# Layer 1 finishes its column pairs one by one, and layer 2 adds the relu to the masked fifth of s_j

## The chip, the cores and the metric

The kernel runs on the 8 cores of one Trainium2 chip, one graph of the batch on each core; the cores exchange nothing. The time is the device time in microseconds (us) of the slowest core. Engines: TensorE (PE) for matrix products and transposes, VectorE (DVE), ScalarE (ACT), GpSimd (POOL), SyncE (SP) for DMA.

## The reference

Four graph layers follow each other on x (1024 nodes, 128 features per graph), each as `x = x + layer(relu(layernorm(x)), adj)`. The change touches the second and the third of them, called layer 1 and layer 2:

```python
# layer 1: mean over the neighbours, two weights, leaky relu
counts = mask.sum(axis=1)
pooled = jnp.einsum('boi,bod->bid', mask, nodes)
pooled = jnp.where(counts[..., None] > 0, pooled / jnp.maximum(counts, 1.0)[..., None], 0)
updated = nodes @ B + pooled @ W
return jax.nn.leaky_relu(updated, negative_slope=0.1)

# layer 2: attention by two vectors
Wh = jnp.einsum('bnd,de->bne', h, W)
s_i = Wh @ a_src
s_j = Wh @ a_dst
e = jax.nn.leaky_relu(s_i[:, :, None] + s_j[:, None, :], negative_slope=0.2)
e = jnp.where(adj == 0, -jnp.inf, e)
attention = jax.nn.softmax(e, axis=-1)
h_prime = jnp.einsum('bij,bjd->bid', attention, Wh)
```

Layer 0 is attention with a score chosen by edge type, layer 3 attention with a bilinear score.

## The kernel before, in words

A core holds its graph as 8 row tiles of 128 nodes. Every engine walks one list of events, `order`, which is written out by hand (`order_of`) and, for the attention layers, made by `tile_loop` from the steps in `LOOPS`; each engine issues, in the order of the list, the instructions of the events that concern it, and the engines meet by semaphores alone. So the place of an event in the list sets its place in the queue of each engine that takes part in it.

Between two layers x is normalised in the groups of `GROUPS`: for layer 2 these are rows 0 to 3 (g0), 4 and 5 (g1), 6 and 7 (g2). `stats` (VectorE, L1007 to L1019) makes mean and variance, `rstd` (GpSimd, L482, L489) the inverse deviation and the bias, `norm` (ScalarE L826 and L823, VectorE L1031) the normalised rows `hn`, `fill turn_h` transposes them on TensorE (L641), and `empty turn_h` takes them from PSUM as a high half (ScalarE, L850) and a low half (VectorE, L1046). `warm` events (L574) are products of the identity into a bank that nobody reads; each waits for the statistics of a group.

Layer 1: `proj` makes two products of each row pair, of which one (`hw`) is summed over neighbours. `pool` steps are these sums on TensorE (L681, L683): one step for each of four column pairs and each half of the rows, 16 matmuls a step; k = 0 takes rows 0 to 3, k = 1 rows 4 to 7. A column pair is complete after both of its steps. Then `degree` (VectorE, L1075, L1077) makes the inverse count. Columns 0 to 3 are finished by `update` on VectorE (L1084), `leaky` on VectorE (L1092) and `x_add` on GpSimd (L505); columns 4 to 7 by one `degree` of four columns, `mean` on ScalarE (L834), two `own` on GpSimd (L510), `leaky` and `x_add` on VectorE (L1092, L1099). `witness` events (L1224) gather on VectorE whether an edge type above 1 occurs.

Layer 2: `s_j` fills make s_j along the rows in PSUM, ScalarE copies them out (L875); `wh` fills make Wh and, as column 128, s_i times 4 (`whv`, L871). For tile t, `z` = s_j + minus (the mask, -1e37 where there is no edge) is made by VectorE for tiles 0 (in two parts, L1150) and 1 (L1152), by GpSimd for tiles 2 to 7 (L547). ScalarE takes relu(4 z + 4 s_i) from z (L904), VectorE adds 0.2 of z to it and finds the row's maximum in the same instruction (L1158), and makes the bias (L955). ScalarE's exp (L918), TensorE's 8 transposes (L752), the copies out of PSUM (VectorE L1194, ScalarE L928) and 16 product passes (L771) follow, and VectorE adds the quotient to x (L1214). In the list the tiles overlap as in `LOOPS["2"]`: relu of tile t, exp of tile t-1, transposes of tile t-1 ahead of the products of tile t-2.

## Time and profile before

| | us |
|---|---|
| median of 3 runs (159.67 to 160.3) | 160.21 |
| the profiled execution, its time | 159.48 |
| the profiled execution, span of its slowest core (core 4) | 157.6 |
| spans of the 8 cores | 155.8 to 157.6 |
| busy on core 4: TensorE / its weight loads / VectorE / ScalarE / GpSimd | 136.3 / 110.7 / 123.5 / 104.7 / 64.0 |

Times in rows are us from the start of the span unless marked ns. A row of a timeline is: start, duration, engine, line, operation, output and inputs with shape and type, count, and in brackets how long the engine stood idle before it and whom it waited for. L12 is line 12 of the kernel. Names of engines in rows are those in the section on the chip. Layer 0 ends near 60, layer 1 near 79, layer 2 near 115.

### The profile page before, as it was taken

To read this page: it belongs to the slowest core of one execution; us is meant where nothing else is said; L and a number is where in the kernel's file an instruction comes from. 1 tells how busy PE (TensorE), PEld (TensorE's weight loads), DVE (VectorE), ACT (ScalarE), POOL (GpSimd) and SP (SyncE) were. 2 spreads that over 40 slices of the span, in tenths; PEclk is the share of its full clock that TensorE was granted. 3 is DMA by queue.
4 is the path that set the end of the run, shared out by engine and by line. 5 is a ranking of instruction groups with operands and counts; after the bars stand their busy time and mean duration, and the time that the engine had idled before them with its cause. 6 is when DMAs were issued, how large, how long until landed. Compare 5 with 4: busy or idle time off the path is not lost.

```text
span 157.6 us, 3509 instructions; the slowest of 8 cores (155.8 to 157.6 us)
## 1 busy us (share of the span) xinstructions
PE 136.3 (87%) x1273; PEld 110.7 (70%) x1273; DVE 123.5 (78%) x355; ACT 104.7 (66%) x199; POOL 64.0 (41%) x78
## 2 busy tenths in 40 slices
PE   6989798999979899899969679999997679999780
PEld 6865374658737688689957669999972357777770
DVE  1868888998899996687777777899589889888850
ACT  3166669775767675710188999994766698887720
POOL 1695605994000032701840899300456075552000
PEclk9999999999999999999999969999999999999998
DMA  5789990000000000000000000000000000002021
GB/s 133 158 157 125 153 153 9 0 4 0 2 0 4 0 0 4 4 0 4 0 0 4 0 0 0 4 0 4 0 0 4 0 0 0 4 0 67 0 56 25
DMA packets 3748, 4.26 MB, mean 27 GB/s; under 512 B 272, under 2 KB 2448, under 8 KB 3728
## 3 DMA queue, kind: packets, MB, share of 16 engines
q0 software_dynamic: 1152, 2.10, 9.4%
q1 hardware_dynamic: 2576, 1.90, 4.8%
q8 instruction: 11, 0.18, 0.5%
q14 instruction: 9, 0.07, 0.2%
HBM read 5.57 MB, written 0.52 MB: 39 GB/s over the span
## 4 chain that ended last, share of the span: by engine, by line
PE 56%; DVE 18%; ACT 10%; issue 8%; POOL 3%; DMA 2%; ACTq 0%; DVEq 0%; POOLq 0%
PE turned L752 10%; PE out_ps L771 8%; PE scores L433 7%; PE scores L435 6%; PE scores L434 6%; PE out_ps L433 3%; PE out_ps L435 2%; PE out_ps L434 2%; DVE scores L1124 2%; DMA xs<-in_x 2%; DVE pT L1200 2%; POOL rstd L482 2%; DVE stats L1007 2%; DVE src_lo L1059 2%; PE scores L681 2%
## 5 line engine op out<-in xcount | busy, mean ns | idle before, releaser
L752 PE MATMUL turned<-ident,probs 128*128 128x128 f32 x192 | 26.3, 281 | 4.4 <-ACT probs L918 3.3
L918 ACT ACTIVATE probs<-z,exp_bias 128x1024 f32<-128x1024 f32 x24 | 27.6, 1153 | 3.2 <-DVE exp_bias L955 3.1
L752 PEld LDWEIGHTS turned<-ident,probs 128*128 128x128 f32 x192 | 21.9, 145 | 7.5 <-ACT probs L918 6.5
L482 POOL TENSOR_TENSOR rstd<-var_eps,minus_half 128x2 f32<-128x2 f32 (+1 forms) x11 | 9.8, 887 | 38.7 <-DVE minus_mean L1014 38.6
L1200 DVE TENSOR_TENSOR pT<-turned,pT 128x512 f16<-128x512 f32 x32 | 20.5, 683 | 3.6 <-ACT pT L934 3.5
L934 ACT ACTIVATE pT<-turned 128x512 f16<-128x512 f32 x32 | 17.4, 600 | 5.0 <-PE turned L752 5.0
L433 PE MATMUL out_ps<-val_hi,pT 128*128 128x128 f16 x112 | 19.5, 219 | 0.5 <-DVE xs L1214 0.5
L435 PE MATMUL out_ps<-val_hi,pT 128*128 128x128 f16 x112 | 19.5, 219 | 0.0
L434 PE MATMUL out_ps<-val_lo,pT 128*128 128x128 f16 x112 | 19.5, 219 | 0.0
L574 PE MATMUL out_ps<-ident 128*128 128x128 f32 x108 | 15.5, 308 | 1.6 <-POOL ident L472 1.6
L574 PEld LDWEIGHTS out_ps<-ident 128*128 128x128 f32 x108 | 14.8, 222 | 1.8 <-POOL ident L472 1.6
L884 ACT ACTIVATE probs<-scores 128x512 f32<-128x512 f32 x16 | 9.6, 600 | 9.2 <-DVE scores L1124 9.0
L553 POOL TENSOR_TENSOR z<-z,minus 128x1024 f32<-128x1024 f32 x5 | 10.7, 2133 | 11.2 <-ACT z L911 11.2
L826 ACT ACTIVATE hn<-xs,norm_bias,rstd 128x128 f32<-128x128 f32 x21 | 9.0, 487 | 9.3 <-POOL norm_bias L489 9.2
L547 POOL TENSOR_TENSOR z<-s_j,minus 128x1024 f32<-128x1024 f32 x6 | 12.6, 2137 | 6.2 <-ACT whv L871 6.2
L433 PE MATMUL scores<-dst_hi,src_hi 128*128 128x512 f16 x32 | 12.1, 379 | 2.9 <-DVE top L965 1.5
L771 PE MATMUL out_ps<-whv,pT 128*128 128x128 f32 x112 | 14.1, 281 | 0.0
L1124 DVE COPY_PREDICATED scores<-code,scores 128x512 f32<-128x512 int16 x16 | 11.0, 688 | 3.5 <-PE scores L435 3.3
L771 PEld LDWEIGHTS out_ps<-whv,pT 128*128 128x128 f32 x112 | 13.7, 199 | 0.0
L435 PE MATMUL scores<-dst_hi,src_lo 128*128 128x512 f16 x32 | 12.1, 379 | 0.0
L434 PE MATMUL scores<-dst_lo,src_hi 128*128 128x512 f16 x32 | 12.1, 379 | 0.0
L433 PEld LDWEIGHTS out_ps<-val_hi,pT 128*128 128x128 f16 x112 | 10.9, 98 | 1.4 <-issue 0.7
(242 smaller groups left out, 345.8 us busy)
## 6 DMA issues: line engine op xcount, KB each, us to landing
code<-in_adj POOLq DMA_DIRECT2D x8, 256.0 KB, 9.0
xs<-in_x SPq DMA_DIRECT2D x2, 256.0 KB, 3.4
w_later<-in_later SPq DMA_DIRECT2D x1, 384.0 KB, 7.2
w_early<-in_early SPq DMA_DIRECT2D x1, 256.0 KB, 6.1
out_x<-xs SPq DMA_DIRECT2D x1, 256.0 KB, 2.5
w_early<-in_early SPq DMA_DIRECT2D x1, 195.5 KB, 6.5
out_x<-xs SPq DMA_DIRECT2D x1, 128.0 KB, 3.6
out_x<-xs SPq DMA_DIRECT2D x2, 64.0 KB, 2.8
```

What stands on the lines that cost most here:

```text
L433: nc.tensor.matmul(psum, lhs[0], rhs[0], start=start, stop=False)
L434: nc.tensor.matmul(psum, lhs[0], rhs[1], start=False, stop=False)
L435: return nc.tensor.matmul(psum, lhs[1], rhs[0], start=False, stop=stop)
L482: ins = nc.gpsimd.tensor_tensor(rstd[:, b:e], var_eps[:, b:e], minus_half[:, b:e], ALU.pow)
L547: nc.gpsimd.tensor_tensor(z[:, g % Z, :], s_j[:, :], minus[:, t, :], ALU.add).then_inc(z_ready, 1)
L574: nc.tensor.matmul(bank[:, 0:P], ident[:, :], ident[:, :], start=True, stop=True)
L752: mm = nc.tensor.transpose(turned[:, hf, j * P:(j + 1) * P], probs[:, g % 2, c * P:(c + 1) * P], ident[:, :])
L771: mm = nc.tensor.matmul(to, pT_whole(g)[:, c, :], whv[:, c, 0:D], start=c == 0, stop=c == R - 1)
L918: nc.scalar.activation(probs[:, g % 2, :], z[:, g % Z, :], ACT.Exp, bias=exp_bias[:, g % 2:g % 2 + 1], accum_out=row_sum[:, g % 4:g % 4 + ...
L934: nc.scalar.activation(pT_hi[:, g % 2, 4 * hf:4 * hf + 4, :], turned[:, hf, :].rearrange("p (j i) -> p j i", i=P), ACT.Copy).then_inc(pT_h ...
L1124: nc.vector.copy_predicated(base, mask, scores[:, 2 * hf + 1, :]).then_inc(picked, 1)
L1200: nc.vector.tensor_tensor(pT_lo[:, g % 2, 4 * hf:4 * hf + 4, :], turned[:, hf, :].rearrange("p (j i) -> p j i", i=P), pT_hi[:, g % 2, 4 * ...
```

## The change

In layer 1 `turn_h` of the last row pair goes ahead of the first pool step, and the pool steps interleave: the second steps of column pairs 0 and 1 come before the first steps of pairs 2 and 3, so that the pairs are completed one after the other. `x_add` of columns 0 to 3 moves from GpSimd to VectorE. Of columns 4 to 7, pair 4-5 keeps `mean` on ScalarE and `own` on GpSimd; pair 6-7 gets `degree` and `update` on VectorE, placed behind the statistics of g0. One warm event of 8 is gone, one of 5 has 6 and stands behind the transposes of g0. Group 0's low half is taken before VectorE's share of g2's norm, group 1 is normalised after the high half of g0, and the s_j and wh fills alternate; the last `wh` copy moves behind the first exp.

In layer 2, the reference's s_j comes out scaled by 0.2 and s_i by 0.8; ScalarE makes relu(4 s_j + s_i') directly from s_j, in one instruction for every tile, and no longer from the masked z; VectorE adds this relu to z with factor 1.0. The add of minus for tile 1 on VectorE follows the reduction of tile 0. The reduction now waits for z, the relu does not.

```diff
-    order += [pool0[0]] + norm(1, *g2) + [("fill",) + t3, pool0[1], ("empty",) + p2, ("empty",) + t3, ("fill",) + p3]
-    order += seen[0:2] + pool0[2:] + [("empty",) + p3] + seen[2:4] + pool1
+    order += norm(1, *g2) + [("fill",) + t3, pool0[0], ("empty",) + p2, ("empty",) + t3, ("fill",) + p3, pool0[1]]
+    order += seen[0:2] + [("empty",) + p3] + seen[2:4] + [pool1[0], pool1[1], pool0[2], pool1[2], pool0[3], pool1[3]]
...
-    order += [("degree", 0, 2), ("update", 0, 2), ("degree", 2, 4), ("update", 2, 4), ("leaky", 0, 4), ("x_add", 0, 4),
-              ("degree", 4, 8)]
-    order += [("mean", 4, 8), ("own", 4, 6), ("own", 6, 8)]
-    order += [("warm", 14, (1, 6, 8), OUT), ("stats", 2) + g0, ("rstd", 2) + g0, ("warm", 8, (2,) + g0, OUT)]
+    order += [("degree", 0, 2), ("update", 0, 2), ("degree", 2, 4), ("update", 2, 4), ("leaky", 0, 4),
+              ("degree", 4, 6), ("mean", 4, 6), ("own", 4, 6), ("x_add", 0, 4)]
+    order += [("warm", 14, (1, 6, 8), OUT), ("stats", 2) + g0, ("rstd", 2) + g0]
+    order += [("degree", 6, 8), ("update", 6, 8)]
     order += [("leaky", 4, 8), ("x_add", 4, 8), ("stats", 2) + g1, ("rstd", 2) + g1] + norm(2, *g0) + [("fill",) + t0]
     on_act, on_dve = norm(2, *g2)
-    order += [("warm", 5, (2,) + g0, OUT), ("stats", 2) + g2, ("rstd", 2) + g2] + norm(2, *g1) + [("fill",) + t1]
-    order += [on_dve, ("empty",) + t0, on_act, ("fill",) + t2, ("fill",) + s0]
-    order += [("empty",) + t1, ("empty",) + t2, ("empty",) + s0, ("fill",) + s2, ("fill",) + s1]
-    order += [("fill",) + w0, ("fill",) + w1, ("empty",) + s2, ("empty",) + s1, ("empty",) + w0]
+    order += [("warm", 6, (2,) + g0, OUT), ("stats", 2) + g2, ("rstd", 2) + g2, ("empty",) + t0, on_dve]
+    order += norm(2, *g1) + [("fill",) + t1, on_act, ("fill",) + t2, ("fill",) + s0, ("empty",) + t1, ("empty",) + t2]
+    order += [("fill",) + w0, ("fill",) + s1, ("fill",) + s2, ("fill",) + w1]
+    order += [("empty",) + s0, ("empty",) + w0, ("empty",) + s1, ("empty",) + s2]
...
-    beside = {(0, "A"): [("fill",) + w2, ("fill",) + w3, ("empty",) + w1, ("empty",) + w2, ("empty",) + w3],
+    beside = {(0, "A"): [("fill",) + w2, ("fill",) + w3, ("empty",) + w1, ("empty",) + w2],
+              (1, "B"): [("empty",) + w3],
...
-                        elif ev == ("x_add", 0, 4):
-                            pool.wait_ge(pooled, 1)
-                            nc.gpsimd.tensor_tensor(xs[:, 0:4, :], xs[:, 0:4, :], upd[:, 0:4, :], ALU.add
-                                                    ).then_inc(pool_added, 1)
...
-                                nc.scalar.activation(w2_f[:, D:D + 1], turned[:, 1, P:P + 1], ACT.Copy, scale=4.0)
-                                nc.scalar.activation(wj_f[:, :], turned[:, 1, 0:P], ACT.Copy).then_inc(fold_hi, 1)
+                                nc.scalar.activation(w2_f[:, D:D + 1], turned[:, 1, P:P + 1], ACT.Copy, scale=0.8)
+                                nc.scalar.activation(wj_f[:, :], turned[:, 1, 0:P], ACT.Copy, scale=0.2
+                                                     ).then_inc(fold_hi, 1)
...
-                            if t >= 2:
-                                act.wait_ge(z_ready, t - 1)
-                            elif t == 1:
-                                wait_emptied(act, before(ev))
-                                act.wait_ge(z0_ready, len(Z0_PARTS) + 1)
-                            else:
-                                wait_emptied(act, before(ev))
+                            wait_emptied(act, before(ev) if t < 2 else rows_of("wh", 2, t, t + 1))
+                            if t == 0:
                                 act.wait_ge(pooled, 2)
...
-                            for b, e in Z0_PARTS if t == 0 else ((0, R),):
-                                ks = slice(b * P, e * P)
-                                if t == 0:
-                                    act.wait_ge(z0_ready, e * len(Z0_PARTS) // R)
-                                nc.scalar.activation(pair(t)[:, ks], z[:, g % Z, ks], ACT.Relu,
-                                                     bias=whv[:, t, D:D + 1], scale=4.0).then_inc(relu2, 1)
+                            nc.scalar.activation(pair(t), s_j[:, :], ACT.Relu, bias=whv[:, t, D:D + 1], scale=4.0
+                                                 ).then_inc(relu2, 1)
...
-                                nc.vector.tensor_tensor(z[:, (g + 1) % Z, :], s_j[:, :], minus[:, t + 1, :], ALU.add
+                            elif t == 1:
+                                nc.vector.tensor_tensor(z[:, g % Z, :], s_j[:, :], minus[:, t, :], ALU.add
...
-                            dve.wait_ge(relu2, t + len(Z0_PARTS))
-                            settled(nc.vector.tensor_tensor_reduce(z[:, g % Z, :], z[:, g % Z, :], pair(t), 0.2, LOWEST,
+                            dve.wait_ge(z0_ready, len(Z0_PARTS) + min(t, 1))
+                            if t >= 2:
+                                dve.wait_ge(z_ready, t - 1)
+                            dve.wait_ge(relu2, t + 1)
+                            settled(nc.vector.tensor_tensor_reduce(z[:, g % Z, :], z[:, g % Z, :], pair(t), 1.0, LOWEST,
```

## Rows read from the trace of the kernel before

**Rows 1.** The cores: span and mean granted TensorE clock of each.

```profile
core 3: 155.8 us, clock 1.000
core 4: 157.6 us, clock 0.989
```

**Rows 2.** Core 1, stretches: length, busy time of each engine (instructions), granted clock, DMA.

```profile
core 1 of [0, 1, 2, 3, 4, 5, 6, 7], span 157.4 us
...
122.00:125.00 3.00, 2.40 (x7) 0.98 (x8) 2.67 (x7) 1.24 (x2) 0.00 (x0) 0.64 0.00 0
```

**Rows 3.** The chain of waits that ended last, core 4: start, duration, what.

```profile
94.68 2.50 PE out_ps L771 x16
...
98.06 1.79 PE out_ps L771 x16
```

**Rows 4.** Timeline of TensorE, core 4, end of layer 1 to layer 2's loop.

```profile
67.97 0.27 PE L433 MATMUL turned<-wb_hi,hT_hi 128*128 128x256 f16 x1 [0.23 <-DVE hT_lo L1046]
...
74.05 5.45 PE L574 MATMUL out_ps<-ident 128*128 128x128 f32 x44
81.04 0.63 PE L641 MATMUL spare<-ident,hn 128*128 128x128 f32 x4 [1.53 <-ACT hn L826]
...
86.32 2.90 PE L574 MATMUL out_ps<-ident 128*128 128x128 f32 x24
90.53 1.09 PE L752 MATMUL turned<-ident,probs 128*128 128x128 f32 x8 [1.32 <-ACT probs L918]
92.71 1.97 PE L752 MATMUL turned<-ident,probs 128*128 128x128 f32 x8 [1.08 <-ACT probs L918]
```

**Rows 5.** Timeline of VectorE, core 4, the same stretch.

```profile
69.58 0.42 DVE L1064 TENSOR_TENSOR hw_lo<-turned,hw_hi 128x256 f16<-128x256 f32 x1 [0.54 <-ACT hb L869]
...
71.61 0.16 DVE L1075 TENSOR_SCALAR degree<-scores 128x2 f32<-128x2 f32 x1 [0.28 <-PE scores L683]
...
72.65 0.16 DVE L1075 TENSOR_SCALAR degree<-scores 128x2 f32<-128x2 f32 x1
...
75.84 0.87 DVE L1007 BATCH_NORM_STATS2 stats<-xs 128x6 f32<-128x128 f32 x4 [1.10 <-POOL xs L505]
...
77.31 0.68 DVE L1092 SCALAR_TENSOR_TENSOR upd<-upd 128x512 f32<-128x512 f32 x1
78.02 0.69 DVE L1099 TENSOR_TENSOR xs<-xs,upd 128x512 f32<-128x512 f32 x1
78.75 0.49 DVE L1007 BATCH_NORM_STATS2 stats<-xs 128x6 f32<-128x128 f32 x2
...
83.45 0.76 DVE L1046 SCALAR_TENSOR_TENSOR hT_lo<-scores,hT_hi 128x256 f16<-128x256 f32 x2 [0.43 <-ACT hT_hi L850]
...
86.18 1.22 DVE L1152 TENSOR_TENSOR z<-s_j,minus 128x1024 f32<-128x1024 f32 x1
87.32 1.22 DVE L1158 CUSTOM_DVE_ANT_0 z<-z,scores 128x1024 f32<-128x1024 f32 x1
```

**Rows 6.** Timeline of ScalarE, core 4, the same stretch.

```profile
79.24 2.51 ACT L826 ACTIVATE hn<-xs,norm_bias,rstd 128x128 f32<-128x128 f32 x6 [3.34 <-POOL norm_bias L489]
...
85.16 0.38 ACT L875 ACTIVATE s_j<-turned 128x256 f32<-128x256 f32 x1
...
85.97 1.30 ACT L904 ACTIVATE scores<-z,whv 128x512 f32<-128x512 f32 x2
...
88.20 1.12 ACT L904 ACTIVATE scores<-z,whv 128x1024 f32<-128x1024 f32 x1
...
91.43 1.13 ACT L918 ACTIVATE probs<-z,exp_bias 128x1024 f32<-128x1024 f32 x1
```

**Rows 7.** Timeline of GpSimd, core 4, from the end of layer 0.

```profile
57.25 1.03 POOL L482 TENSOR_TENSOR rstd<-var_eps,minus_half 128x4 f32<-128x4 f32 x1 [19.73 <-DVE minus_mean L1014]
...
77.41 1.46 POOL L482 TENSOR_TENSOR rstd<-var_eps,minus_half 128x4 f32<-128x4 f32 x1 [0.30 <-DVE minus_mean L1014]
...
87.63 12.62 POOL L547 TENSOR_TENSOR z<-s_j,minus 128x1024 f32<-128x1024 f32 x6 [6.14 <-ACT whv L871]
```

More of the change, by code:

```diff
@@ L339, in one_pass @@
             mean_done = sem(tag + "mean_done")
-            pool_added = sem(tag + "pool_added")
             own_done = sem(tag + "own_done")
@@ L1000, in _ @@
                                 dve.wait_ge(x_added, R + e)
-                            elif (layer, b) == (2, 0):
-                                dve.wait_ge(pool_added, 1)
                             if layer == 1:
@@ L1090, in _ @@
                             if b:
-                                dve.wait_ge(own_done, 2)
+                                dve.wait_ge(own_done, 1)
                             nc.vector.scalar_tensor_tensor(upd[:, b:e, :], upd[:, b:e, :], 0.1, upd[:, b:e, :],
@@ L1095, in _ @@
                             _, b, e = ev
-                            if b == 0:
-                                continue
                             dve.wait_ge(pooled, e // 4)
```

## The prediction

> **What bounds the kernel now.** I read first the table of the cores: the slowest core spans 157.6 us, core 3 155.8 [rows 1]. They differ by TensorE's clock: 2.4 GHz throughout on core 3, for a while 1.2 on core 4. Core 1, 157.4 long, had such a fall too, but later, in layer 3's start (0.64 from 122 to 125) [rows 2]. The chain of waits of the slow core says where the end is made: from the second set of transposes of layer 2 (92.71) to the last product of that layer every piece is TensorE, eight transposes (98.06 - 94.68 - 2.50 = 0.88) and sixteen product passes (1.79), so 2.66 a row tile [rows 3]. No edit touches what TensorE does in that stretch; layer 2 can gain only by reaching its start earlier. On the slow core the first pieces of the stretch ran at 1.2 GHz (1.97 and 2.50 instead of some 0.9 to 1.1 and 1.79), 1.8 lost [rows 3, 4]; that is just what it has over core 3.
>
> Ahead of 92.71 no engine is the bound; the chain runs through VectorE, ScalarE and GpSimd, step by step, from the first `degree` (71.61) on [rows 5]. So I read each engine's timeline from 60 to 98 us, and move every instruction of the new order by hand. All the times below are of the profiled execution, 159.48: its span of 157.6 and 1.9 outside it. The median of the runs, 160.21, stands 0.5% above it, and I take a gain off either.
>
> **1. End of layer 1, TensorE.** The last `turn_h` goes ahead of the first pool sum, so `proj` of the last pair starts earlier than 67.97 [rows 4], by up to one group of sixteen matmuls. A group costs (74.05 - 67.97 - 0.65 for the proj) / 6 = 0.90 [rows 4]. The transpose then waits for VectorE's and ScalarE's halves of `hn`; I take 0.75 of the 0.90: proj at 67.2. From proj's start to the end of VectorE's hw_lo before: 69.58 + 0.42 - 67.97 = 2.03 [rows 4, 5]; so now 69.25, and the first sum over rows 4 to 7 starts at 69.5. Before, two groups filled this wait; now only one (pool0[1], to 68.8) stands there, and TensorE waits 0.7. With the waits ahead of proj the last group ends 0.9 later, at 74.9 instead of 74.05. But pair 0 is complete at 69.5 + 0.9 + 0.2 = 70.65, where before it was 71.61: 0.95 sooner. Pairs 1, 2 and 3 end at about 71.5, 73.3 and 75.1.
>
> **2. End of layer 1, VectorE.** Before, from `degree` of pair 0 to the wait for GpSimd is 75.84 - 1.10 - 71.61 = 3.13 of work, then 1.10 of waiting for GpSimd's x_add, then the statistics of group 0 at 75.84 [rows 5]. Now: 70.65 + 3.13 + x_add on VectorE 0.71 (the other half's x_add takes 0.69, and 0.73 to the next instruction) = 74.47, 1.37 sooner. Pair 2 (73.3) is there in time. The statistics of group 0 take 77.31 - 75.84 = 1.47: 75.94. Now comes work that ScalarE and GpSimd did: `degree` and `update` of pair 3, 72.65 - 71.61 = 1.04 [rows 5]; pair 3's sums (75.1) are long there, so the late TensorE is hidden, with 0.9 of slack. `leaky` starts at 77.0, x_add 77.7, the statistics of group 1 at 78.46 against 78.75. So of 1.37 only 0.29 is left for groups 1 and 2. ScalarE's mean and GpSimd's one `own` (0.71, after 74.4) for pair 2 end by 75.2, hidden under all this.
>
> **3. To hT.** Group 0's rstd starts at 76.04 instead of 77.41. It took 1.46 there, and 1.03 for the same shape at 57.25 [rows 7]. It began inside VectorE's `leaky` (77.31, two SBUF inputs); now it stands beside `degree` and `update`, and I take 1.03, 1.46 as the other bound. ScalarE starts the norm of group 0 at 79.24 before [rows 6], 1.83 after rstd; now between 77.45 and 77.9 (four of 0.42). t0's transposes at 79.3 to 79.7; hi part (0.60) done 80.5 to 80.95; norm of group 1 to 81.4 to 81.7; ScalarE's half of group 2 to 82.0. On VectorE the centred `hn` is done at 80.97 (0.29 sooner), then lo of t0 0.69, then its half of group 2: 81.9. So t2's transposes start at 82.1 to 82.2 whichever bound holds; before, t1 and t2 went together at about 82.6, held by the 5 warm matmuls. Now 6 warm ones (1.5) lie between t0 and t1, and end at 81.2 to 81.6, when ScalarE's norm is ready: hidden. From t2's start, transposes 0.38, hi 0.38, lo 0.42 and three handovers: 83.4. Before, lo of t1 and t2 ended at 83.45 + 0.76 = 84.21 [rows 5]. That is 0.8 sooner: 0.3 from part 2, 0.5 from hT pieces no longer queued behind one another.
>
> **4. s_j and wh.** Two `wh` fills (0.34 each) and s_j's now alternate; w0 lies under lo of t2, w1 comes after s2. The last s_j copy ended at 85.16 + 0.38 = 85.54, 1.33 after lo [rows 6]; now 83.4 + 1.35 = 84.75.
>
> **5. The first relu.** Before: s_j, VectorE's add of minus, relu in two halves (1.30 from 85.97), then the reduction at 87.32 [rows 5, 6]. Now ScalarE reads s_j at once, 1.12 for 128x1024 (the row at 88.20 [rows 6]): 84.78 to 85.90, and VectorE's second half-add, 84.78 to 85.47, lies beside it. The reduction of tile 0 starts at 85.95, 1.37 sooner.
>
> **6. The second tile.** ScalarE: after the relu only two `wh` copies instead of three stand (0.3 each): the relu of tile 1 starts at 86.5 against 88.20, exp of tile 0 at 87.56, its bias being ready at 85.95 + 1.41 = 87.36. Then the third copy (0.3), relu of tile 2, exp of tile 1 at 90.04 against 91.43 [rows 6]. VectorE: the add for tile 1 (1.22 [rows 5]) was under ScalarE's relu; now it comes behind the reduction of tile 0: 87.29 to 88.51, reduction of tile 1 88.56, bias ready 89.97. That is a tie with ScalarE's 90.04, so it costs nothing, with no slack. Transposes of tile 1 start 92.71 - 91.43 = 1.28 later: 91.32 against 92.71. **Gain 1.39.**
>
> **7. GpSimd.** Its first add waits for VectorE's tile-1 add, so it starts at 88.75 instead of 87.63 [rows 7], and delivers at 90.9, then each 2.1. Now it's the reduction and not the relu that waits for it: reduction 2 at 90.95, bias 92.35, ScalarE's slot for exp 2 at 90.04 + 2.65 = 92.7. Covered by 0.35, and at 2.1 against 2.66 a tile the cover grows. The relu's new constants (scales 0.8, 0.2 and 1.0) change values, not durations.
>
> **A rule against this change.** GpSimd's rstd of 1.46 beside `leaky`, against 1.03 elsewhere [rows 7], and `leaky` and x_add, which run 0.68 and 0.69 there [rows 5], show that VectorE keeps its pace and GpSimd waits. The Trainium skill ("SBUF — State Buffer", Who interferes with whom) says that a VectorE instruction with two SBUF inputs and a GpSimd instruction that reads SBUF exclude one another for the whole instruction. By that rule rstd had to wait for the 0.58 that `leaky` still ran, and the trace agrees nearly: it was 0.43 longer. The small norm_bias of group 0 now falls at 77.2, into `leaky` (77.0 to 77.7) with x_add right behind. If it slips in between, as rstd did before, the norm starts by 77.9, within part 3's bounds. If it misses that gap, it waits for x_add's end at 78.42.
>
> **Rivals.**
> - *norm_bias waits for both.* The norm starts at 78.6, the chain of part 3 moves by 0.7: t2's transposes 82.9, gain 0.65, so 159.55 from 160.21. For it: no gap but 0.03 between `leaky` and x_add. Against: rstd got in at the same place (77.41 + 1.46 is before 78.71) [rows 5, 7].
> - *Only the relu edit pays.* If the reordering brings nothing before s_j (the 0.7 stall and the longer VectorE queue eat it), s_j is ready at 85.54 as now, the reduction at 86.75, bias and exp of tile 1 at 90.8: gain 0.6, 159.6. Against: 0.9 of slack at pair 3 in part 2.
> - *The clock falls earlier: slower.* Eight warm matmuls are dropped, 16 of 44 passes and 2.0 of the 5.45 [rows 4]; TensorE stands from 78.4 to t0's transposes at 79.3 to 79.7. Before, it stood 1.53 there (81.04) and the clock stayed 1.00 on core 4. With t0 as in the first rival the stand is 2.0. A fall there would put t1 to s2 (2.1 of TensorE work) and the first loop pieces (1.8) at 1.2 GHz: 3.9 more, less the 0.65, so 163.4. It decides as soon as one core of the eight falls there, since the price is above every gain here. Against: by part 3 the stand is 0.9 to 1.3, less than the 1.53 that was borne.
> - *The fall at the loop's start goes away.* It came after waits of 1.32 and 1.08 [rows 4]; now the 24 warm passes (2.90) end near 88.2, and the waits are 0.65 and 1.4, 0.35 less in sum. Then core 1's kind sets the end: another 0.2 off, 158.6.
>
> **How the numbers follow.** Forecast as worked out 0.68; without the fall 0.07; norm_bias 0.08; only the relu 0.10; clock earlier 0.07. The forecast is 160.21 - 1.39 = 158.8 (the profiled one 158.1); its own range is 158.3 to 159.3, from the bounds in parts 1 and 3 (0.2) and the half per cent between runs. The wide one, 158.0 to 159.9, takes in the rivals with the small gain. Faster by over 0.5% (0.8 us, about what a measurement can tell from nothing) holds the first two, 0.75; within it the next two, 0.18; slower 0.07.
>
> **What would show it.** Right: pair 0's `degree` near 70.7 with TensorE idle 0.7 before its second sums; no wait of VectorE for GpSimd; group 1's statistics only 0.3 sooner; the last s_j copy ending near 84.75; one relu of 1.12 behind it; exp of tile 1 near 90.0 and transposes near 91.3; GpSimd's first z later than before. Wrong: VectorE waiting for z in tile 2 or later, bias of tile 1 clearly after 90.1, a wait before `degree` of pair 3, a granted clock under 1 between 80 and 90.

## The result, and the profile after

The kernel with the change takes 158.23 us, the median of four runs (157.23 to 158.37); the kernel before, on the same chip, 159.94. The ratio of the two is 0.988, with an interval of 0.984 to 0.992. The change makes it faster by 1.2%: the means of the four runs differ by 1.9 us, the medians by 1.7. The forecast was 158.8, with a range of 158.0 to 159.9.

The profiled execution took 158.37 us. Its table of the cores, span and mean granted TensorE clock, shortest and longest core:

```profile
core 2: 153.8 us, clock 1.000
...
core 5: 156.5 us, clock 0.978
```

Core 5 is the slowest for two reasons. The clock fell in the third layer's start, as on core 1 of before [rows 2], which cost 0.45 here, and it had already fallen for a while in layer 0, so that everything from there on runs 1.46 us late: its first rstd starts at 58.71, where core 4 of before has it at 57.25 [rows 7]. That delay lies ahead of the first edit. For the comparison I therefore subtract 1.46 from core 5's times, or count from that rstd. Counted so, every milestone below agrees on all eight cores to within 0.06 us, in either kernel.

VectorE's timeline, core 5 of after, from the end of layer 1 into layer 2's loop (start us, us, what, idle before and its releaser):

```profile
72.19 0.16 DVE L1061 TENSOR_SCALAR degree<-scores 128x2 f32<-128x2 f32 x1 [0.20 <-PE scores L679]
...
75.26 0.69 DVE L1083 TENSOR_TENSOR xs<-xs,upd 128x512 f32<-128x512 f32 x1
75.99 0.87 DVE L993 BATCH_NORM_STATS2 stats<-xs 128x6 f32<-128x128 f32 x4
...
77.46 0.15 DVE L1061 TENSOR_SCALAR degree<-scores 128x2 f32<-128x2 f32 x1
...
78.49 0.69 DVE L1078 SCALAR_TENSOR_TENSOR upd<-upd 128x512 f32<-128x512 f32 x1
79.22 0.69 DVE L1083 TENSOR_TENSOR xs<-xs,upd 128x512 f32<-128x512 f32 x1
79.95 0.49 DVE L993 BATCH_NORM_STATS2 stats<-xs 128x6 f32<-128x128 f32 x2
...
84.14 0.76 DVE L1032 SCALAR_TENSOR_TENSOR hT_lo<-scores,hT_hi 128x256 f16<-128x256 f32 x2 [0.85 <-ACT hT_hi L847]
...
87.39 1.22 DVE L1146 CUSTOM_DVE_ANT_0 z<-z,scores 128x1024 f32<-128x1024 f32 x1 [0.62 <-ACT scores L892]
...
88.73 1.22 DVE L1137 TENSOR_TENSOR z<-s_j,minus 128x1024 f32<-128x1024 f32 x1
89.98 1.22 DVE L1146 CUSTOM_DVE_ANT_0 z<-z,scores 128x1024 f32<-128x1024 f32 x1
...
92.44 1.22 DVE L1146 CUSTOM_DVE_ANT_0 z<-z,scores 128x1024 f32<-128x1024 f32 x1 [0.36 <-issue]
...
95.90 0.35 DVE L1202 SCALAR_TENSOR_TENSOR xs<-out_ps,row_inv,xs 128x128 f32<-128x128 f32 x1
...
105.29 1.22 DVE L1146 CUSTOM_DVE_ANT_0 z<-z,scores 128x1024 f32<-128x1024 f32 x1 [0.32 <-issue]
```

The wait of 1.10 for GpSimd's x_add [rows 5] is gone: VectorE's own x_add (75.26) runs straight into the statistics of group 0 (75.99). The new work of pair 3 (77.46) stands between those and `leaky`, without a wait, so the statistics of group 1 come only 0.26 sooner. VectorE's add for tile 1 now lies behind the first reduction, at 88.73. Two waits are new: the reduction of tile 2 (92.44) stands 0.36 behind what came before, that of tile 7 (105.29) 0.32.

ScalarE's timeline, core 5 of after, the same stretch:

```profile
79.32 1.65 ACT L823 ACTIVATE hn<-xs,norm_bias,rstd 128x128 f32<-128x128 f32 x4 [3.43 <-POOL norm_bias L489]
...
85.64 0.41 ACT L872 ACTIVATE s_j<-spare 128x256 f32<-128x256 f32 x1
86.13 1.12 ACT L892 ACTIVATE scores<-s_j,whv 128x1024 f32<-128x1024 f32 x1
...
91.43 1.15 ACT L906 ACTIVATE probs<-z,exp_bias 128x1024 f32<-128x1024 f32 x1
```

The relu is one instruction of 1.12 that follows the last s_j copy at once; before it was two, 1.30 together, behind VectorE's add [rows 6].

TensorE's timeline, core 5 of after:

```profile
71.01 0.22 PE L677 MATMUL scores<-hw_hi,code 128*128 128x129 f16 x1 [0.66 <-DVE hw_lo L1050]
...
76.44 3.34 PE L570 MATMUL out_ps<-ident 128*128 128x128 f32 x28
81.11 0.63 PE L637 MATMUL spare<-ident,hn 128*128 128x128 f32 x4 [1.32 <-ACT hn L823]
...
90.25 1.09 PE L748 MATMUL turned<-ident,probs 128*128 128x128 f32 x8 [0.84 <-ACT probs L906]
92.72 1.14 PE L748 MATMUL turned<-ident,probs 128*128 128x128 f32 x8 [1.38 <-ACT probs L906]
```

The new wait of 0.66 ahead of the second sums, 28 warm passes instead of 44, a stand of 1.32 before t0's transposes instead of 1.53 [rows 4], and the transposes of tile 1 at 92.72: 34.01 after the first rstd of layer 1, against 35.45 before.

GpSimd's timeline, core 5 of after:

```profile
77.56 1.02 POOL L482 TENSOR_TENSOR rstd<-var_eps,minus_half 128x4 f32<-128x4 f32 x1 [0.87 <-DVE minus_mean L1000]
79.08 0.20 POOL L489 TENSOR_TENSOR norm_bias<-minus_mean,rstd 128x4 f32<-128x4 f32 x1 [0.51 <-POOL rstd L482]
...
90.17 12.64 POOL L543 TENSOR_TENSOR z<-s_j,minus 128x1024 f32<-128x1024 f32 x6 [7.49 <-DVE z L1137]
```

The six adds are the z of tiles 2 to 7, 2.1 each: that of tile 2 is there at 92.3, that of tile 7 at 102.8.

The chain of waits of core 5 in layer 2's loop (start, us, what):

```profile
93.86 1.79 PE out_ps L767 x16
95.65 0.87 PE turned L748 x8
96.52 1.89 PE out_ps L767 x16
...
107.27 1.88 PE out_ps L767 x16
```

Two of the product pieces are 1.89 and 1.88 long instead of 1.79 [rows 3], on a core whose clock is 1.00 there. That is one fault of the forecast; the other stands at the very end. What SyncE waited for, core 3 of before (the undisturbed one), then core 4 of after (what it waited for, us, times, longest):

```profile
SPq L1261 <- PEq L1261: 1.1, 1, 1.1
```

```profile
SPq L1249 <- PEq L1249: 0.2, 1, 0.2
```

The program's last wait is 0.2 to 1.2 us on the cores of before and 0.2 on all eight of after. The row names TensorE's queue, but at this line all engines meet: each issues a last DRAIN (an instruction of its queue) and goes on when all have done so. The DRAINs of the same two cores (line, queue, count, ns, first and last start):

```profile
L1261 PEldq DRAIN  x1: 191/191/191, 151.6 to 151.6; - x1
...
L1261 SPq DRAIN  x1: 7/7/7, 154.7 to 154.7; - x1
L1261 DVEq DRAIN  x1: 34/34/34, 155.6 to 155.6; - x1
```

```profile
L1249 DVEq DRAIN  x1: 34/34/34, 151.9 to 151.9; - x1
...
L1249 SPq DRAIN  x1: 7/7/7, 154.3 to 154.3; - x1
```

In before TensorE is there 4 us ahead; the last to come is VectorE, on seven of the eight cores. In after VectorE comes long before SyncE, which comes last on all eight.

The whole account, in us. A segment is the difference of two milestones, on an undisturbed core where the clock matters:

| segment | before | after | difference |
|---|---|---|---|
| first rstd of layer 1 to the transposes of tile 1, layer 2 | 35.45 | 34.01 | -1.44 |
| from there to the end of layer 2's last product | 20.67 | 20.88 | +0.21 |
| from there to the last add to x | 39.3 | 39.3 | 0 |
| last add to x to the end of the span, mean of 8 cores | 3.70 | 3.08 | -0.6 |
| cores with a fallen clock, mean over the executions | 3.9 of 8 | 3.2 of 8 | about -0.1 on a mean core |

A fall costs some 1.3, and 0.7 of 8 cores fewer are 0.1 on the mean. The sum is -1.44 + 0.21 - 0.6 - 0.1 = -1.9. Means over executions, here and below, leave out the slow ones, in which the cores of one die took longer at a lower clock. The mean core's span, over the executions, went from 156.91 to 154.93, the slowest core's from 158.06 to 156.18.

### The profile page after: what moved, and what is told of

The parts are those of the page before. It is cut to its first block and busy times, and to the rows that moved or that the text cites. A ratio compares the mean times of both kernels' runs of the same rounds, so it can differ in the third digit from the quotient of the medians.

```text
span 156.5 us, 3488 instructions; the slowest of 8 cores (153.8 to 156.5 us)
## 1 busy us (share of the span) xinstructions
PE 136.0 (87%) x1259; PEld 108.7 (69%) x1259; DVE 125.1 (80%) x359; ACT 103.6 (66%) x196; POOL 61.7 (39%) x76
## 5 line engine op out<-in xcount | busy, mean ns | idle before, releaser
L482 POOL TENSOR_TENSOR rstd<-var_eps,minus_half 128x2 f32<-128x2 f32 (+1 forms) x11 | 9.3, 847 | 36.7 <-DVE minus_mean L1000 36.6
L570 PE MATMUL out_ps<-ident 128*128 128x128 f32 x94 | 12.9, 299 | 1.6 <-POOL ident L472 1.6
L570 PEld LDWEIGHTS out_ps<-ident 128*128 128x128 f32 x94 | 12.3, 213 | 1.6 <-POOL ident L472 1.6
L767 PEld LDWEIGHTS out_ps<-whv,pT 128*128 128x128 f32 x112 | 13.0, 192 | 0.1
```

Source lines behind the costliest of these rows:

```text
L570: nc.tensor.matmul(bank[:, 0:P], ident[:, :], ident[:, :], start=True, stop=True)
L767: mm = nc.tensor.matmul(to, pT_whole(g)[:, c, :], whv[:, c, 0:D], start=c == 0, stop=c == R - 1)
```

## The experiments

In what follows "transposes" is the start of tile 1's transposes counted from the first rstd of layer 1 (35.45 before, 34.01 after), "loop" the second row of the table, "tail" the fourth. The mean core is the mean over a kernel's executions; with 4 to 23 of them its standard error is 0.03 to 0.13 us.

### The relu edit alone

```diff
 # the kernel before, with the change's edits to L904 to L1158 only:
-    nc.scalar.activation(pair(t)[:, ks], z[:, g % Z, ks], ACT.Relu,
-                         bias=whv[:, t, D:D + 1], scale=4.0).then_inc(relu2, 1)
+    nc.scalar.activation(pair(t), s_j[:, :], ACT.Relu, bias=whv[:, t, D:D + 1], scale=4.0
+                         ).then_inc(relu2, 1)
 # with the folded scales 0.8 and 0.2, the reduction's 1.0, tile 1's add behind the first reduction
```

> The kernel before with the relu edit alone (relu from s_j, tile 1's add behind tile 0's reduction, scales 0.8 and 0.2), its order list untouched. Measured from the start of layer 1's first rstd, the transposes of tile 1 of layer 2 start at 35.45 us before and 34.01 after. Theory (both edits pay, as forecast): the last s_j copy stays where it was (28.29), and from there the way of the changed kernel holds, 6.68: transposes at 34.97, 0.5 sooner than before. Rival 'only the relu edit pays': the whole 1.4 is here, transposes at 34.0. TensorE's program is as long as before, so by the code-length theory the tail behind the last add to x is 3.7 as before (SyncE waits about 0.9 for TensorE's queue), where the changed kernel has 2.6 to 3.6 (wait 0.2); if the tail's gain comes from the relu edit it is short here. Time: 0.5 under before, 159.5.

Measured: 159.33 us, ratio 0.995 (0.993 to 0.998). Transposes 35.30, a gain of only 0.15. The first relu did not start sooner (28.71 after the rstd, as before), because in the old order the first `wh` copy still stands between s_j and the relu: on core 6 the last s_j copy is at 85.34, the `wh` copy at 85.68, the relu at 86.15. The loop is 20.88, so the 0.21 belongs to this edit. Over both, the edit is worth nothing up to the end of layer 3; what the run gained is in its tail, 2.99, with the last wait 0.2 on all cores.

### The order alone

```diff
 # the changed kernel, with L892, L1134 to L1146 and the two folded scales as before
```

> The changed kernel with its new order list and x_add on VectorE, but the relu taken from the masked z as before. Theory: the last s_j copy ends 0.95 sooner as in the changed kernel (27.33 from the first rstd of layer 1), and from there the way of before, 7.16: tile 1's transposes at 34.5, 0.95 sooner than before. Rival 'only the relu edit pays': transposes at 35.4. TensorE's program is 28 instructions shorter than before, so by the code-length theory the tail has the short wait (0.2) and layer 2's loop from tile 1's transposes to its end is 20.88 instead of 20.67. Time: 0.95 - 0.2 + 0.7 = 1.45 under before.

Measured: 158.13 us, ratio 0.989 (0.986 to 0.992). Transposes 34.30, loop 20.67, tail 3.15. So the order brings 1.15 of the 1.44 by itself, and the relu edit on top of it 0.29, of which it gives back 0.21. The loop of 20.88 that I expected here was wrong: with the old relu edit GpSimd's first z is early again. The rival by which only the relu edit pays is refuted; it is nearly the reverse.

### Before, with TensorE standing longer at the end of layer 1

```diff
-    ("rstd", 2) + g0, ("warm", 8, (2,) + g0, OUT)]
+    ("rstd", 2) + g0, ("warm", 1, (2,) + g0, OUT)]
```

> The kernel before with the warm event of 8 identity products made 1: nothing that computes is changed, TensorE has 28 instructions less, as many as the changed kernel. Code-length theory: the times up to tile 1's transposes are as before (35.45), layer 2's loop is 20.88 instead of 20.67, and at the end SyncE waits 0.2 for TensorE's queue instead of 0.9 in the mean: 0.5 faster, 159.4. Rival (the tail's gain comes from the edits' earlier work, or is chance): tail 3.7 and wait 0.9 as before, time as before or slower. The rival 'the clock falls earlier' of the prediction: with TensorE standing 3.2 ahead of layer 2's first transposes the granted clock falls between 80 and 90, about +2.

Measured: 161.26 us, ratio 1.008 (1.006 to 1.010). TensorE's timeline and two stretches of core 5 (length, busy time of the engines, granted clock, DMA):

```profile
81.17 1.09 PE L641 MATMUL spare<-ident,hn 128*128 128x128 f32 x4 [3.09 <-ACT hn L826]
```

```profile
78.00:82.00 4.00, 0.91 (x5) 0.86 (x5) 3.44 (x17) 2.51 (x6) 2.74 (x5) 0.86 0.00 0
82.00:86.00 4.00, 3.56 (x20) 2.96 (x19) 1.45 (x3) 2.02 (x5) 0.00 (x0) 0.71 0.00 0
```

The stand before t0's transposes is 3.1 instead of 1.53, and the clock falls at 79.8 to 82.1, on all eight cores. Transposes 36.5 to 37.5, that is 1.1 to 2.1 later. The loop is 20.67 on five cores; on the other three (1, 3 and 5) the clock falls a second time at its start, and it is 22.3. So the mechanism of the forecast's slower rival is real; the changed kernel, whose stand there is 1.32, did not meet it. Its price was put too high: 3.9, against 1.1 to 2.1 on the five cores with one fall, which covers part of the stretch only, and 3.0 to 3.2 on the three that fell again at the loop's start. The median of the times rose by 1.3.

The tail is 3.62 and the last wait 0.6 to 1.2, as before: that TensorE's program is shorter is not what changes the tail.

### After, with TensorE kept busy in layer 3's start

```diff
-    (2, "A"): [seen[7]],
+    (2, "A"): [("warm", 7, (3,) + GROUPS[3][2], OUT), seen[7]],
```

> The changed kernel with 7 identity products more, ahead of the third tile's scores of layer 3, where TensorE stands 2.15: as many instructions as before. Code-length theory: tail and wait go back to before's (3.7, 0.9), so 0.7 slower at the end on every core. Clock theory: no core loses its clock in layer 3's start (2 of 8 cores did in each of the two profiled executions, at about 1 us each), so the slowest core is one with the fall in layer 2 (1.4) or none; in sum 0.3 to 0.7 slower than the changed kernel on undisturbed cores, and about its time on the slowest. Rival (stand of 2.15 has nothing to do with the falls): they stay as frequent as before, 2 of 8 cores.

Measured: 158.15 us, ratio 0.989 (0.985 to 0.993). No core falls in layer 3's start any more; four of eight fall at layer 2's loop, and 2.8 of 8 over four executions, against 3.2. The time is that of the changed kernel. Closing one of the two places hardly lowers the number of falls; that they move to the other place rests on this one profile. TensorE has as many instructions as in before, and still the tail is 3.22 and the last wait 0.2: the return to 3.7 that I expected did not come.

### After, with the add for tile 1 on GpSimd

```diff
-    elif t == 1:
-        nc.vector.tensor_tensor(z[:, g % Z, :], s_j[:, :], minus[:, t, :], ALU.add).then_inc(z0_ready, 1)
 # on GpSimd:
-    elif ev[0] == "front0" and ev[1] == 2 and ev[2] >= 2:
+    elif ev[0] == "front0" and ev[1] == 2 and ev[2] >= 1:
```

> The changed kernel with tile 1's add of minus on GpSimd instead of VectorE, so GpSimd starts as soon as s_j is there. Theory (layer 2's loop is 0.21 longer in the changed kernel because GpSimd's first z comes late, so the reduction of tile 2 waits 0.36, and with it the add to x that frees the product bank): GpSimd starts 1.1 sooner, delivers tiles 1 and 2 at 29.8 and 31.9 after the first rstd of layer 1, tile 2's reduction no longer waits, and the loop from tile 1's transposes to its end is 20.67 again. Transposes of tile 1 stay at 34.0, since ScalarE's queue bounds them as the tie of the prediction says, or come up to 0.1 sooner. Time: 0.2 under the changed kernel. Rival (the 0.21 comes from ScalarE's or TensorE's own queue): 20.88 stays.

Measured: 158.03 us, ratio 0.987 (0.983 to 0.991), not to be told from the changed kernel by its time. By the trace it can be. GpSimd's and VectorE's timelines, core 1:

```profile
85.73 10.53 POOL L543 TENSOR_TENSOR z<-s_j,minus 128x1024 f32<-128x1024 f32 x5 [4.34 <-DVE z L1134]
```

```profile
88.00 1.22 DVE L1143 CUSTOM_DVE_ANT_0 z<-z,scores 128x1024 f32<-128x1024 f32 x1 [0.46 <-POOL z L543]
...
90.39 1.22 DVE L1143 CUSTOM_DVE_ANT_0 z<-z,scores 128x1024 f32<-128x1024 f32 x1
...
94.40 0.35 DVE L1199 SCALAR_TENSOR_TENSOR xs<-out_ps,row_inv,xs 128x128 f32<-128x128 f32 x1
```

GpSimd starts its adds right behind VectorE's for tile 0. The reduction of tile 2 (90.39) waits for nothing, and the add to x (94.40) comes 2.96 after the transposes of tile 1 (91.44), where in the changed kernel it is 95.90 - 92.72 = 3.18. The loop is back at 20.67 and the transposes stay at 34.0; the mean core gains 0.28, under two standard errors of that difference. Both long product pieces are gone, and both waits. For tile 2 that shows GpSimd's late first z as the cause. For tile 7 it doesn't: in the changed kernel that z was there at 102.8 and the relu at 104.8, and the reduction started at 105.29.

### Before, with waits added to VectorE's program

```diff
     dve.wait_ge(relu2, t + len(Z0_PARTS))
+    for _ in range(1 + (t >= 2)):
+        dve.wait_ge(z0_ready, len(Z0_PARTS) + 1)      # long since true
```

> The kernel before with 14 more waits on VectorE in layer 2 (on a count reached long before), as many as the relu edit adds there; nothing else. Theory of the tail: with before and e3 a code packet lands about 2.3 after the last store's start, with the changed kernel, e1, e2 and e4 none does that late, and SyncE's last wait is 0.2 instead of 0.9; the relu edit alone did that, and its change in length is mostly VectorE's. If VectorE's program length decides, the tail here is 3.0 instead of 3.7 and the wait 0.2, 0.6 faster than before, 159.3. Rival (ScalarE's length, or a mechanism of the edits themselves): tail 3.7, wait 0.9, time as before. All stages up to the last add to x as before.

Measured: 159.79 us, ratio 1.000 (0.997 to 1.003). In its profile the tail is 3.04 and the last wait 0.2, as expected of a kernel whose VectorE runs through more instructions; but the mean core is only 0.25 shorter over the executions, and the time doesn't show it. VectorE's last DRAIN comes 0.54 after its last branch, on all eight cores; in before it comes 2.8 to 3.5 after.

### Before, with the waits in the part of the program that is not run

```diff
     dve.wait_ge(relu2, t + len(Z0_PARTS))
+    for _ in range(2 * (1 + (t >= 2)) if all_types else 0):
+        dve.wait_ge(z0_ready, len(Z0_PARTS) + 1)
```

> The kernel before with 28 more waits on VectorE, all of them in the second pass (the one for all edge types), which is skipped on these inputs: no instruction that runs is added, only the place of VectorE's last code moves as far as in e6 (14 in each pass). If the place of the last code makes the tail: no code packet after the last store, SyncE's last wait 0.2 instead of 0.9, as in e6; every stage up to the last add to x to 0.05 as before, the loop 20.67 (e6's 20.74 was its running waits); mean core over all executions 0.3 to 0.7 under before. Rival (the waits that run in e6 did it, by another timing of VectorE near the end): a late packet, wait 0.9 and tail 3.7 as before.

Measured: 159.9 us, ratio 1.000 (0.997 to 1.002). The tail is 3.84 and the last wait stays on seven of eight cores, up to 1.8 us on the slowest core of its profile; VectorE's last DRAIN comes 2.9 to 3.7 after its last branch.

Together with the run before, this says that what VectorE runs matters to this wait, and that 28 waits more in the part it skips do not take it away. Whether it is the number of instructions that VectorE runs or their timing these two do not separate, and they do not give the size: see below.

### After, with TensorE kept busy in both places

```diff
-    (1, "B"): [("empty",) + w3], (0, "C"): [("warm", 8, (2,) + g2, OUT)], (1, "C"): [("warm", 4, (2,) + g2, OUT)],
+    (1, "B"): [("empty",) + w3], (2, "B"): [("warm", 5, (2,) + g2, OUT)],
+    (0, "C"): [("warm", 8, (2,) + g2, OUT)], (1, "C"): [("warm", 6, (2,) + g2, OUT)],
 # and the seven in layer 3 as above
```

> The changed kernel with e4's 7 identity products in layer 3, and in layer 2 two more ahead of tile 0's transposes and 5 between the transposes of tiles 0 and 1, where TensorE stands 1.4. Clock theory (each stand gives a core its fall; 4 of 8 cores fell at layer 2's loop start in e4, none in layer 3's): no core below 1.00 between 88 and 130, so the loop is 20.88 on all cores instead of 22.2 on the fallen, transposes of tile 1 stay at 34.0, the slowest core is an undisturbed one, and the time is 1.0 to 1.3 under the changed kernel, 156.9. Rival (the falls follow a period of their own and only move on): some cores fall elsewhere, with the price in layer 3 or layer 0, and the time stays 158.1.

Measured: 156.45 us, ratio 0.978 (0.973 to 0.983). The stages are those of the changed kernel (transposes 34.01, loop 20.88), but only 0.2 of 8 cores fall: one core in four executions, and that one in layer 0. Core 3, the stretch of the loop's start and that of layer 3's:

```profile
90.00:96.00 6.00, 5.75 (x50) 5.38 (x50) 5.49 (x15) 6.00 (x10) 6.00 (x4) 1.00 0.00 0
118.00:128.00 10.00, 8.58 (x67) 5.95 (x66) 8.86 (x16) 7.81 (x12) 3.91 (x3) 1.00 0.00 0
```

The slowest core goes from 156.18 to 154.83, the mean core from 154.93 to 154.15 (four executions of either kernel). That is the second thing about this kernel: it is timed by the slowest of eight cores, and with three or four of them falling the slowest is one that fell.

### The combined version

```diff
 # both of the above: warm passes in both places, the add for tile 1 on GpSimd;
 # and the four wh copies on VectorE:
-ENDS_ON_ACT = ("val", "wh", "s_j")
+ENDS_ON_ACT = ("val", "s_j")
-    (0, "A"): [("fill",) + w2, ("fill",) + w3, ("empty",) + w1, ("empty",) + w2],
+    (0, "A"): [("fill",) + w2, ("fill",) + w3, ("empty",) + w1], (1, "A"): [("empty",) + w2],
```

> The changed kernel with e5's move, e7's identity products, and the four wh copies moved from ScalarE to VectorE (which stands 0.6 ahead of tile 0's reduction). ScalarE's queue from the first relu to exp of tile 1 loses three copies of 0.3, one of them under the wait for the bias of tile 0; VectorE gets two copies ahead of tile 1's reduction. Theory (ScalarE bounds exp of tile 1): transposes of tile 1 at 33.55 instead of 34.0, loop 20.7, no falls: 1.9 under the changed kernel, 156.2. Rival (VectorE's copies push the bias of tile 1): transposes at 34.0 or later, and only e7's and e5's gains stay, 156.7.

Measured: 155.73 us (155.62 to 156.04), ratio 0.975 (0.970 to 0.980): faster than both kernels. Transposes 33.55, loop 20.67, and the spans of all cores within 1 us; TensorE's timeline on core 3 around the loop's start:

```profile
88.73 1.09 PE L750 MATMUL turned<-ident,probs 128*128 128x128 f32 x8 [0.31 <-ACT probs L908]
89.66 1.28 PE L572 MATMUL out_ps<-ident 128*128 128x128 f32 x10
90.91 1.14 PE L750 MATMUL turned<-ident,probs 128*128 128x128 f32 x8
```

The stands of 0.84 and 1.38 of the changed kernel are filled with passes over the identity that nothing waits for.

### After, with x_add of the first half back on GpSimd

```diff
 # the list keeps ("own", 4, 6), ("x_add", 0, 4); on GpSimd:
+    elif ev == ("x_add", 0, 4):
+        pool.wait_ge(pooled, 1)
+        nc.gpsimd.tensor_tensor(xs[:, 0:4, :], xs[:, 0:4, :], upd[:, 0:4, :], ALU.add).then_inc(pool_added, 1)
 # on VectorE, ahead of the statistics of group 0 (and its own x_add of that half left out):
+    elif (layer, b) == (2, 0):
+        dve.wait_ge(pool_added, 1)
```

> The changed kernel with x_add of columns 0 to 3 given back to GpSimd, the rest of the new order kept. By the prediction's part 2 VectorE saves 0.71 of x_add and waits for GpSimd instead: leaky ends 73.4, x_add on GpSimd 73.5 to 74.75 (1.27 before), the statistics of group 0 at 74.85 instead of 74.47, so 0.38 later, and everything behind on VectorE with it: statistics of group 1 at 21.6 instead of 21.23 after the first rstd, the last s_j copy and tile 1's transposes 0.35 later (34.35 instead of 34.01). Time 0.35 over the changed kernel. Rival (moving x_add does nothing, the interleaved pool sums are the whole gain of the order): 34.0, same time.

Measured: 160.91 us, ratio 1.007 (1.004 to 1.010), a miss of my expectation by far. Core 1, GpSimd's, VectorE's and TensorE's timelines, then a stretch with its granted clock:

```profile
74.00 0.72 POOL L511 TENSOR_TENSOR upd<-upd,hb 128x256 f32<-128x256 f32 x1 [8.06 <-ACT upd L836]
74.68 1.26 POOL L506 TENSOR_TENSOR xs<-xs,upd 128x512 f32<-128x512 f32 x1
```

```profile
76.05 0.87 DVE L1000 BATCH_NORM_STATS2 stats<-xs 128x6 f32<-128x128 f32 x4 [2.79 <-POOL xs L506]
```

```profile
81.12 0.63 PE L642 MATMUL spare<-ident,hn 128*128 128x128 f32 x4 [3.31 <-ACT hn L828]
```

```profile
82.00:86.00 4.00, 4.00 (x24) 3.46 (x23) 2.14 (x6) 2.35 (x7) 0.74 (x2) 0.60 0.00 0
```

On GpSimd the add stands behind `own`, which waits for ScalarE's mean of pair 2. So the statistics of group 0 come 2.0 late, not 0.4. TensorE, with its 28 warm passes, then stands 3.31, and the clock falls at 81.1 to 83.0 on five of eight cores; the other three fall at the loop's start, and core 7 falls in both places. Transposes 36.0 where it hadn't fallen, 36.9 to 37.2 where it had. The loop of an undisturbed core is 20.78: tile 2's reduction waits 0.36 for its z as in the changed kernel, that of tile 7 waits for nothing.

### The same, with x_add ahead of own

```diff
-    ("degree", 4, 6), ("mean", 4, 6), ("own", 4, 6), ("x_add", 0, 4)]
+    ("x_add", 0, 4), ("degree", 4, 6), ("mean", 4, 6), ("own", 4, 6)]
```

> As e10, but x_add stands ahead of own in the list, so GpSimd takes it right behind leaky and not behind own, which waits for ScalarE's mean. e10 was 2.0 later at the statistics of group 0 and lost the clock before layer 2 on 5 of 8 cores, since TensorE stood 3.3; here the queue is out of the way. Theory (the move itself is worth x_add's longer duration on GpSimd less what VectorE saves): statistics of group 0 at 17.65 after the first rstd of layer 1 instead of 17.28, everything behind 0.38 later, tile 1's transposes at 34.4; TensorE stands 1.7, and no core falls between 78 and 90. Time 0.4 over the changed kernel, 158.6. Rival (GpSimd's queue was not the cause, leaky's end is seen late): 19.3 as in e10.

Measured: 158.04 us, ratio 0.988 (0.981 to 0.994). GpSimd, core 0:

```profile
73.48 1.28 POOL L506 TENSOR_TENSOR xs<-xs,upd 128x512 f32<-128x512 f32 x1 [7.12 <-DVE upd L1085]
74.71 0.73 POOL L511 TENSOR_TENSOR upd<-upd,hb 128x256 f32<-128x256 f32 x1
```

Statistics of group 0 0.43 later than in the changed kernel, transposes 34.39, 0.38 later as expected, a stand of 1.70 and no fall before 90. The loop is 20.78 again. The mean core is 0.24 longer. One exchange of two neighbours in GpSimd's list is worth 1.6 at the transposes and nearly 3 us of time. And of the 1.44 of the change, moving x_add to VectorE carries only 0.38. The relu edit has 0.29, and the other 0.8 belongs to the other moves in the order together; the forecast put it down to the earlier pair 0 and the hT pieces, and no run takes these apart.

### Before, with TensorE kept busy in both places

```diff
-    (1, "C"): [("warm", 4, (2,) + g2, OUT)],
+    (1, "C"): [("warm", 7, (2,) + g2, OUT)], (2, "B"): [("warm", 4, (2,) + g2, OUT)],
 # and the seven in layer 3
```

> The kernel before, nothing of the change, with e7's remedy: 7 identity products in layer 3's stand of 2.15, in layer 2 three more ahead of tile 0's transposes and 4 between the transposes of tiles 0 and 1, whose stand was 1.08. Theory (the falls are independent of the change and cost the slowest core 1.3): fallen cores 0 to 0.5 of 8 instead of 3.4 to 4.4, every stage of an undisturbed core as before (35.45, 20.67, 39.3), mean core 0.8 and slowest core 1.3 less, time 158.6. Rival (e7's gain needs the changed kernel's earlier start): falls and time as before.

Measured: 158.74 us, ratio 0.992 (0.989 to 0.995). All stages as before (35.46, 20.67, 39.3), tail 3.77; 0.1 of 8 cores fall instead of 4.1. The slowest core gains 1.28, the mean core 0.7. The gain by the clock is thus the same on either kernel, about 1.3, and adds to that of the change.

## Why the prediction was right or wrong

**Parts 1 to 6, up to the transposes of tile 1: right.** With 1.46 subtracted, pair 0's `degree` is at 70.73 (forecast 70.65), group 0's statistics at 74.53 (74.47), group 1's at 78.49 (78.46), the last s_j copy ends at 84.59 (84.75), the reduction of tile 0 starts at 85.93 (85.95), tile 1's bias ends at 89.93 (89.97), exp starts at 89.97 (90.04) and the transposes at 91.26 (91.32). The gain was 1.44, worked out as 1.39. The forecast's own marks held: TensorE's wait of 0.66 (0.7), no wait for GpSimd at the statistics, no granted clock under 1 between 80 and 90.

**norm_bias.** It started at 79.08, while `leaky` (78.49 to 79.18) was running out, and ended 79.28, inside x_add (from 79.22): it got in around the gap of 0.03, after a wait of 0.51 (0.15 is usual there). All eight cores show it so. So the norm began at 79.32, or 77.86, inside the bounds of part 3, and the rival in which it waits for both is refuted. VectorE kept its 0.69 for both. The rule of the Trainium skill ("SBUF — State Buffer", Who interferes with whom) that I weighed there, a VectorE instruction with two SBUF inputs and a GpSimd instruction that reads SBUF exclude one another for the whole instruction, agrees nearly: norm_bias came 0.35 later than usual, and `leaky` had 0.45 still to run by its row. And rstd, which now stands beside small instructions, took 1.02 instead of 1.46 [rows 7].

**How the gain is shared: not worked out.** The forecast had no split. The rival on the relu edit gave it 0.6 alone; it has 0.15 alone and 0.29 on top of the order, less 0.21 in the loop.

**Part 7: a step that failed, by 0.2 to the slow side.** Its numbers held: first z of GpSimd at 88.71 (88.75), the reduction of tile 2 at 90.98 (90.95), exp 2 at 92.63 (92.7). "Covered by 0.35" was true of exp. But the reduction is in VectorE's queue, and behind it stand the copy of pT and the add to x, which the step did not list. The add to x frees the bank that TensorE's second product goes into. It came 0.2 late, and the product piece took 0.10 more (1.89): the loop of 20.78 in the two experiments where only this wait is left. This is what the forecast had named as proof against itself, VectorE waiting in tile 2, yet put at nothing. The other 0.1 (the piece of 1.88 at 107.27) came the same way, by an add to x behind a reduction that stood 0.32, but not from a late z: z and relu of tile 7 were ready 2.5 and 0.5 earlier. With the relu edit alone VectorE stands 0.28 just behind that reduction, ahead of the add to x, with the same effect. What holds VectorE there no run shows.

**The end of the program: the step that put the time outside its own range.** The sum stopped at layer 2 and put any change behind it at nothing, without a reason. Layer 3 was fixed, 39.3 in both. The tail was not: 3.70 before, 3.08 after. The last wait accounts for it: 0.86 and 0.17 in the mean of the cores. Over the executions the mean core changes by -0.56 with the relu edit alone, of which +0.06 is in the stages; by -1.91 with the order alone, of which -1.15 is. So each leaves 0.6 to 0.75 that comes from the tail (and a little from falls). Without this term the forecast was 0.6 too slow, and the loop's 0.21 made it too fast. Another part of the 0.6 between 158.8 and 158.23 is the number that the gain was taken off: 160.21 was the median of three runs, and with the fourth it is 159.94.

**What is shown of the tail, and what stays open.** The last wait is one for VectorE. In the kernel before, and in the three experiments where the wait stayed, VectorE's last DRAIN comes 2.8 to 3.7 us after its last branch; in the changed kernel and the other nine experiments it comes 0.5 to 0.7 after, and the wait is 0.2 on every core. What VectorE does in these 3 us the profile does not show. It is not the length of TensorE's program, as the wait goes with either edit, stays with the shorter program of the third experiment and does not return with the longer one of the fourth. It is not a packet of the instruction queue that only those four kernels have near the end, as it starts 0.2 to 0.6 us after the last instruction. Added waits on VectorE took the delay away when they were run and not when they were skipped. But they brought the mean core only 0.25 against the profile's 0.6, so how much the wait is worth over many executions is not settled, nor why VectorE is late.

**The clock.** The rival in which the fall at the loop's start goes away did not come true on the whole. In the profile cores 0 and 6 fell there and 5 and 7 in layer 3, against 4 and 7, and 1 and 6, before. The number fell only from 3.9 to 3.2 of 8. The waits there were 0.84 and 1.38, where the rival had 0.65 and 1.4. The 1.8 that the forecast put down to core 4's fall is 1.55 in the loop (22.22 against 20.67); core 4 had also reached the first rstd of layer 1 0.52 later than core 3, and its tail was 0.26 shorter, so that the agreement with the difference of the spans was luck. The slower rival did not happen either, with a stand of 1.32; two experiments, with stands of 3.1 and 3.3, show that it was there to be had.

**The range.** 158.0 to 159.9 held the time. The likeliest case's own range, 158.3 to 159.3, missed it by 0.1: right in its mechanism up to the transposes of tile 1, and its middle off by the terms above, which partly cancel.

## What to carry to other kernels

When an operand comes later, list everything that stands behind its reader in that engine's queue, not only the reader's own result; here the copy and the add behind a covered reduction cost 0.1. Work the sum to the last instruction of the program, and where all engines meet look at who comes last, not at the name in the row. And where the slowest of several cores is timed, see whether its clock fell in a stretch in which TensorE stands: passes over the identity that nothing waits for were worth 1.3 us on either kernel, near to what the whole reordering brought.

## What the runs showed of the hardware

- Between the end of layer 1 and layer 3's start TensorE's clock fell in three places, each behind a stand of TensorE, on most cores in one of them at most, in two on three cores of the third experiment and one of the tenth. The stands were 3.1 to 3.3 at the end of layer 1 (the clock fell on all eight cores, or five), 0.84 and 1.38, or 1.32 and 1.08, on either side of eight transposes at the loop's start, and 2.14 in layer 3's start. It did not fall behind single stands of 1.32, 1.53 and 1.70 at the end of layer 1. Core 5 of after in the last of them, then core 0 at the loop's start (length, busy times, granted clock):

```profile
124.00:128.00 4.00, 4.00 (x16) 2.49 (x16) 2.74 (x7) 3.43 (x6) 2.13 (x1) 0.57 0.00 0
```

```profile
90.00:96.00 6.00, 4.99 (x30) 4.99 (x31) 4.16 (x12) 6.00 (x9) 6.00 (x4) 0.72 0.00 0
```

- Cores that run the same instructions at the same times do not all fall. About four of eight did in the kernel before, and other ones in other executions. What tells them apart no trace here shows.
- A fall costs 1.3 to 1.6 in the loop's start (loop 22.25 and 22.27 against 20.88 in after, 21.95 and 22.22 against 20.67 in before) and 0.45 to 1.3 in layer 3's.
- A GpSimd instruction of 0.20 finds its way in where two VectorE instructions with two inputs follow one another 0.03 apart, after waiting for the first.
- Between its last branch and its last DRAIN VectorE took 2.8 to 3.7 us in four kernels and 0.5 to 0.7 in ten. Fourteen waits that are long since true, run by VectorE in layer 2, changed the one into the other; 28 in a part that it skips did not.
